# Experts' products from fp16 halves instead of fp32r halves, with scales found on the chip

### Which function is being tuned?

```python
# x: [2, 2048, 512]; w1: [8, 512, 2048]; w2: [8, 2048, 512]; K = 1024
x = x + tanh(g_xattn[0]) * xattn(layernorm(x), ctx, W_kv, b_kv, W_o, b_o)
xf = layernorm(x).reshape(-1, h)
scores = softmax(xf @ router_w + router_b)
G, idx = top_k(scores.T, K)                       # per expert
toks = xf[idx]                                    # [8, 1024, 512]
h1 = relu(einsum('ekh,ehf->ekf', toks, w1) + b1[:, None, :])
eo = einsum('ekf,efh->ekh', h1, w2) + b2[:, None, :]
y = zeros_like(xf).at[idx.reshape(-1)].add((eo * G[..., None]).reshape(-1, h))
x = x + tanh(g_ffn[0]) * y
```

### What does the change do?

Weights, tokens and hidden values become pairs of fp16 halves (`F32R` to `F16` in `weights_hi`, `weights_lo`, `tokens_hi`, `tokens_lo`, `hidden_hi`, `hidden_lo`). Each is multiplied by a power of two first. For the weights the power comes from the expert's largest magnitude: the expert's w1 and w2 are loaded a second time, in 16 transfers of 512 KB through two buffers, and VectorE reduces each to a maximum. This is done for expert 0 in the last attention blocks and for expert e + 1 in steps 0 to 15 of expert e. The maxima go across partitions by three TensorE transposes, ten short VectorE steps and one small product (steps 16 to 18). VectorE, not GpSimd, now makes the weights' low halves, and ScalarE makes each high half in two operations. `raw` has four buffers. The next expert's high halves begin at step 20 instead of 18.

```diff
-RING = 2
+RING = 4
+SCAN = 1024
+SCANS = D * F // (P * SCAN)
# attention, VectorE and loads of expert 0's scans (g is the block of the loop)
+        SCAN_AT = {BLKS - 2: (1, 3, 13, 15), BLKS - 1: (1, 3, 9, 11, 13, 15), BLKS: (1, 3, 5, 7, 13, 15)}
+        SCAN_LOADS = {BLKS - 2: (2, 2, 2), BLKS - 1: (2, 2, 2), BLKS: (2, 2, 0)}
...
# experts
-        wh = sb("weights_hi", [P, FC, 2 * D], F32R)
-        wl = sb("weights_lo", [P, FC, 2 * D], F32R)
+        wh = sb("weights_hi", [P, FC, 2 * D], F16)
+        wl = sb("weights_lo", [P, FC, 2 * D], F16)
...
-        EARLY = FC - 2
+        SCALE_AT = (FC, FC + 1, FC + 2)
+        SPLIT_AT = FC + 4
+        EARLY = STEPS - SPLIT_AT
+        LOW_EARLY = EARLY - 1
...
+            def load_scan(e, n):
+                count = e * (2 * SCANS) + n
+                waits(sp, (s_small, 32), (scan_free, count - 1))
+                sp.dma_start(scan[:, n % 2, :], weights_view(io, n // SCANS, e)[:, n % SCANS * SCAN:(n % SCANS + 1) * SCAN])\
+                    .then_inc(s_scan[n % 2], 16)
...
-            with sp.Fori(0, E) as e:
+            def expert(e, last, first=False):
+                scans = iter(range(2 * SCANS))
                 for c in range(FC):
                     load(e, c)
                     if c == EARLY:
                         load_b2(e)
+                    if first and c >= 2 * LEAD + RING - 1:
+                        for n in islice(scans, 2 if c == 2 * LEAD + RING - 1 else 1):
+                            load_scan(e + 1, n)
+                if not last:
+                    for n in scans:
+                        load_scan(e + 1, n)
...
# ScalarE
-                act.activation(wh[:, c, :], raw[:, c % RING, :], ACT.Copy).then_inc(w_hi, 1)
+                if c == 0:
+                    act.wait_ge(scl_ready, e + 1)
+                for z in range(2):
+                    half = slice(z * D, (z + 1) * D)
+                    done = act.activation(wh[:, c, half], raw[:, c % RING, half], ACT.Copy, scale=scl[:, z, 0:1])
+                done.then_inc(w_hi, 1)
...
# VectorE
+            def split_low(e, c):
+                dve.wait_ge(w_hi, e * FC + c + 1)
+                for z in range(2):
+                    half = slice(z * D, (z + 1) * D)
+                    done = dve.scalar_tensor_tensor(wl[:, c, half], raw[:, c % RING, half], scl[:, z, 0:1], wh[:, c, half],
+                                                    ALU.mult, ALU.subtract)
+                done.then_inc(w_lo, 1)
...
+            def scan_weights(e, n):
+                dve.wait_ge(s_scan[n % 2], e * (SCANS * 16) + (n // 2 + 1) * 16)
+                dve.tensor_reduce(wmax[:, n // SCANS, n % SCANS:n % SCANS + 1], scan[:, n % 2, :], AX.X, ALU.max,
+                                  apply_absolute_value=True).then_inc(scan_free, 1)
...
             def expert(e, last, first=False):
                 for s in range(STEPS):
                     # split_hidden(s + 1) first, as before
+                    if first and 2 * LEAD + s < FC:
+                        split_low(e, 2 * LEAD + s)
+                    if s < FC - LOW_EARLY and not first:
+                        split_low(e, LOW_EARLY + s)
+                    if s >= SPLIT_AT + 1 and not last:
+                        split_low(e + 1, s - SPLIT_AT - 1)
...
+                    if s < 2 * SCANS and not last:
+                        scan_weights(e + 1, s)
+                    if s in SCALE_AT and not last:
+                        for step in range(*SCALE_STEPS[SCALE_AT.index(s)]):
+                            scale_step(e + 1, step)
...
# TensorE
+                    if s == SCALE_AT[1] and not last:
+                        scale_T(e + 1)      # three transposes of a 128x1 column
+                    if s == SCALE_AT[2] and not last:
+                        scale_all(e + 1)    # one product of 6 columns
```

More of the change, by code:

```diff
@@ L57 @@
 SLOTS = TOPK // P
-RING = 2
+RING = 4
+SCAN = 1024
+SCANS = D * F // (P * SCAN)
+TOKEN_TOP = 9
+WEIGHT_TOP = 13
 STEPS = BLOCKS * FC
@@ L109, in waits, with weights_view @@
         engine.wait_ge(semaphore, value)
+def weights_view(io, which, e):
+    flat = (io["w1"].rearrange("e d f -> (e d f)"), io["w2"].rearrange("e f d -> (e f d)"))[which]
+    return flat.rearrange("(q x) -> q x", x=D * F // P)[bass.ds(e * P, P), :]
 def attention_block(nc, io, keep):
@@ L230, in attention_block @@
         xn2_d = io["xn2_d"]
+        scan, wmax, s_scan, scan_free = keep["scan"], keep["wmax"], keep["s_scan"], keep["scan_free"]
         block = ctx.enter_context(nc.Block())
@@ L352, in store_normed, with load_scans @@
                 sp.dma_start(rows(xn2_d, g), xn2[:, :, :]).then_inc(s_xn2st, 16)
+            scan_loads = iter(range(2 * SCANS))
+            def load_scans(count):
+                for n in islice(scan_loads, count):
+                    at_least(sp, scan_free, n - 1)
+                    sp.dma_start(scan[:, n % 2, :], weights_view(io, n // SCANS, 0)[:, n % SCANS * SCAN:(n % SCANS + 1) * SCAN])\
+                        .then_inc(s_scan[n % 2], 16)
             load_rows(0)
@@ L367, in _ @@
                     load(g + 3)
+                scans = SCAN_LOADS.get(g, (0, 0, 0))
+                load_scans(scans[0])
                 if exists(g - 1):
                     store(g - 1)
+                load_scans(scans[1])
                 if exists(g + 1):
                     stack_maxima(g + 1)
+                load_scans(scans[2])
                 if exists(g - 1):
@@ L812, in _ @@
                             query_moments(g + 2)
+                    if i in SCAN_AT.get(g, ()):
+                        n = sum(len(SCAN_AT[k]) for k in range(BLKS - 2, g)) + SCAN_AT[g].index(i)
+                        dve.wait_ge(s_scan[n % 2], 16 * (n // 2 + 1))
+                        dve.tensor_reduce(wmax[:, n // SCANS, n % SCANS:n % SCANS + 1], scan[:, n % 2, :], AX.X, ALU.max,
+                                          apply_absolute_value=True).then_inc(scan_free, 1)
                     if g == 0 and i == 2:
@@ L1166, in experts_block @@
         cnt = sb("count", [P, E])
+        wtop = sb("weights_max", [P, 3])
+        btop = sb("b1_max", [P, E])
+        top = sb("max_all", [1, 3])
+        powers = sb("powers2", [1, 3, 2])
+        ones_f = sb("ones_row2", [1, P])
+        scl = sb("weight_scales", [P, 3, 2])
+        relu_scale = sb("relu_scale", [P, E])
+        b1s = sb("b1_scaled", [P, E * FC])
+        y_next = sb("result_scale_next", [P, 1])
+        y_scale = sb("result_scale", [P, 1])
+        scan, wmax, s_scan, scan_free = keep["scan"], keep["wmax"], keep["s_scan"], keep["scan_free"]
         picked = carried[:, :, :, :].rearrange("p t k j -> p (t k j)")
@@ L1214, in experts_block @@
         y_full, y_free, y_scaled = sem("results_full"), sem("results_free"), sem("results_scaled")
+        wtop_ready, lanes_full, powers_ready, powers_full, scl_ready = (sem(n) for n in (
+            "weights_max_ready", "max_lanes_full", "powers_ready2", "powers_full2", "weight_scales_ready"))
+        scale_lanes = {0: ptr, 1: pc}
         outr = io["out"].rearrange("b s d -> (b s) d")
@@ L1260, in _ @@
                         load_b2(e)
+                    if first and c >= 2 * LEAD + RING - 1:
[4 more added lines that the diff above has]
+                        load_scan(e + 1, n)
+            expert(0, False, first=True)
+            with sp.Fori(1, E - 1) as e:
+                expert(e, False)
+            expert(E - 1, True)
             for slot in range(TT):
@@ L1268, in _ @@
             order.mark(pool.memset(ones[:, :], 1.0))
+            order.mark(pool.memset(ones_f[:, :], 1.0))
             order.mark(pool.memset(before[:, :], 1.0))
@@ L1309, in scatter, with expert @@
                         compute_op=ALU.add).then_inc(s_scat[t], 16)
-            def expert(e, last, first=False):
+            def expert(e, last):
                 gather(e, 1, 0)
                 gather(e, 1, 1)
-                for c in range(2 * LEAD, 9) if first else (EARLY, EARLY + 1):
-                    split_low(e, c)
                 gather(e, 1, 2)
-                for c in range(9, 11) if first else ():
-                    split_low(e, c)
                 gather(e, 1, 3)
-                for c in range(11, FC) if first else ():
-                    split_low(e, c)
                 scatter(e, 0)
@@ L1325, in expert @@
                     gather(e + 1, 0, 1)
[L1326 to L1331, removed]
+                    gather(e + 1, 0, 2)
+                    gather(e + 1, 0, 3)
                 scatter(e, 1)
@@ L1345, in _ @@
             pool.sem_inc(parts_ready, 1)
-            for c in range(LEAD):
-                split_low(0, c)
             for q in range(TT):
@@ L1353, in _ @@
                     .then_inc(s_first[q], 16)
[L1354 to L1357, removed]
+            with pool.Fori(0, E - 1) as e:
                 expert(e, False)
@@ L1377, in tokens_high @@
```

(87 more changed lines are left out.)

23 lines of the change are left out of this document (10 added, 13 removed).

### Where does the old version spend its time?

The page is one execution under the profiler, slowest core; times in us unless marked ns, Lnnn a source line. Parts: engine busy times, 40 slices in busy tenths (PEclk is TensorE's granted clock), DMA queues, the critical chain, the costliest instruction groups (busy, mean ns, idle before and its releaser), DMA issues.

```text
span 2013.9 us, 28052 instructions
## 1 busy us (share of the span) xinstructions
PE 1842.0 (91%) x10242; PEld 1417.2 (70%) x10242; DVE 813.0 (40%) x1598; ACT 644.1 (32%) x976; POOL 738.3 (37%) x518
## 2 busy tenths in 40 slices
PE   7678888886289999999999999999999999999997
PEld 4245444443168888888888888888888888888885
DVE  4687777654724223323322432242233223323221
ACT  2376666662022231133123213312321231232111
POOL 2166666673053452145034314503430541244011
PEclk8679999988589999999999999999999999999998
DMA  4323333322032333134033313312330441233011
GB/s 154 90 78 117 117 117 117 96 85 85 21 120 74 82 101 75 32 101 114 11 71 104 83 14 106 106 32 60 102 97 1 105 111 42 48 101 82 6 21 21
DMA packets 142424, 156.06 MB, mean 77 GB/s; under 512 B 16554, under 2 KB 94762, under 8 KB 142302
## 3 DMA queue, kind: packets, MB, share of 16 engines
q1 hardware_dynamic: 127966, 120.71, 19.6%
q0 software_dynamic: 14336, 33.56, 8.5%
HBM read 106.89 MB, written 33.55 MB: 70 GB/s over the span
## 4 chain that ended last, share of the span: by engine, by line
PE 72%; DVE 2%; POOL 1%; issue 0%; DMA 0%; ACT 0%; DVEq 0%; POOLq 0%
PE p_hidden L1694 12%; PE p_results L1707 12%; PE p_hidden L1696 12%; PE p_hidden L1695 12%; PE p_results L1709 12%; PE p_results L1708 12%; PE p_tokens_T L1682 1%; PE p_counts L1643 1%; PE p_counts L1662 0%; PE p_counts L1682 0%; DVE carried L1462 0%; DVE gathered L1457 0%; POOL out_rows L1307 0%; DVE gathered L1470 0%; DVE onehot_p L1540 0%
## 5 line engine op out<-in xcount | busy, mean ns | idle before, releaser
L1568 DVE CAST hidden_hi<-hidden 128x512 fp32r<-128x512 f32 x256 | 127.5, 498 | 988.9 <-ACT hidden L1372 988.9
L1372 ACT ACTIVATE hidden<-p_hidden,b_T 128x512 f32<-128x512 f32 x256 | 176.3, 689 | 1042.3 <-PE p_hidden L1696 1042.3
L1291 POOL TENSOR_TENSOR weights_lo<-weights_raw,weights_hi 128x1024 fp32r<-128x1024 f32 x128 | 308.3, 2412 | 334.5 <-ACT weights_hi L1367 334.0
L1707 PE MATMUL p_results<-weights_hi,hidden_hi 128*128 128x512 f32 x1024 | 405.6, 396 | 0.0
L1694 PE MATMUL p_hidden<-tokens_hi,weights_hi 128*128 128x512 f32 x1024 | 400.0, 391 | 1.5 <-DVE tokens_lo L1575 1.5
L1695 PE MATMUL p_hidden<-tokens_lo,weights_hi 128*128 128x512 f32 x1024 | 399.3, 390 | 0.0
L1696 PE MATMUL p_hidden<-tokens_hi,weights_lo 128*128 128x512 f32 x1024 | 399.3, 390 | 0.0
L1709 PE MATMUL p_results<-weights_hi,hidden_lo 128*128 128x512 f32 x1024 | 399.2, 390 | 0.0
L1708 PE MATMUL p_results<-weights_lo,hidden_hi 128*128 128x512 f32 x1024 | 399.0, 390 | 0.0
L1307 POOL DMA_INDIRECT out_rows<-results,index_scatter x64 | 100.3, 1567 | 493.0 <-ACT results L1384 477.3
L420 POOL TENSOR_TENSOR probs<-exps,probs 128x512 f16<-128x512 f32 x160 | 188.9, 1185 | 137.1 <-ACT probs L463 135.3
(11 more groups left out here) (262 smaller groups left out, 1937.6 us busy)
## 6 DMA issues: line engine op xcount, KB each, us to landing
weights_raw<-in_w SPq DMA_DIRECT2D x256, 256.0 KB, 2.9
x_in<-in_x SPq DMA_DIRECT2D x8, 1024.0 KB, 5.4
x_rows<-in_x SPq DMA_DIRECT2D x8, 1024.0 KB, 5.6
q_stack<-q_hi SPq DMA_DIRECT2D x64, 128.0 KB, 2.9
out_rows<-x_rows SPq DMA_DIRECT2D x8, 1024.0 KB, 4.2
normed_rows<-x_normed SPq DMA_DIRECT2D x8, 1024.0 KB, 4.4
q_stack<-q_lo SPq DMA_DIRECT2D x32, 128.0 KB, 2.8
q_stack<-in_wkv SPq DMA_DIRECT2D x4, 512.0 KB, 4.9
```

Of the source, the lines that this page charges most:

```text
L1291: pool.tensor_tensor(wl[:, c, :], raw[:, c % RING, :], wh[:, c, :].bitcast(F32), ALU.subtract).then_inc(w_lo, 1)
L1372: act.activation(hf[:, s % 2, :], p1[:, s % 2, :], ACT.Relu, bias=b1t[:, bass.ds(e * FC + s % FC, 1)]).then_inc(relu_done, 1)
L1568: order.mark(dve.tensor_copy(hh[:, s % 2, :], hf[:, s % 2, :]))
L1707: pe.matmul(py[:, t, :], hh[:, s % 2, tok], wh[:, c, D:2 * D], start=c == 0, stop=False)
```

### What were the times without the change?

| what | value |
|---|---|
| median of 3 executions | 2014.91 us (2014.42 to 2015.76) |
| the profiled execution: its own time | 2015.62 us |
| the profiled execution: its span | 2013.9 us |
| mean granted TensorE clock, share of full speed | 0.955 |
| TensorE busy | 1842.0 us, 91% |
| VectorE busy | 813.0 us, 40% |
| ScalarE busy | 644.1 us, 32% |
| GpSimd busy | 738.3 us, 37% |
| bytes moved by DMA | 156.06 MB, mean 77 GB/s |

### Faster or slower?

Change in run time: +0.91%.

The changed kernel takes 2034.03 us (median of 4 executions, 2030.4 to 2038.41); the kernel before, with a fourth execution, 2015.34 us. The ratio is 1.0091, 95% interval 1.0067 to 1.0115: slower by 0.9%. The profiled execution took 2030.4 us, its span is 2028.5 us, 14.6 us longer than before.

A forecast was written before the change was run, and what follows sets the result against it. TensorE was taken to bound the kernel in the experts' stage. The terms summed as 2015 - 63 + 15 + 6 + 5 + 2 = 1980 us; 1976 us was forecast for a possibly milder scan wait, range 1954 to 1999.

The forecast's parts named there:

- fp16 products: Experts' stage, TensorE: 6144 products of 512 columns start about 10.2 ns sooner each than with fp32r, saving about 63 us.
- transposes, scale product and the like: TensorE, per expert: three transposes and a product at one interval each, 4 x 0.227 x 7, adding 6 us.
- first scan of an expert comes late: Step 0 of six experts: transfer issued behind the last weight load, next hidden half 2 to 3 us late, +15 us.
- scans in attention: Last attention blocks: sixteen scans on VectorE, which is 50 to 70% busy there, adding 5 us.
- search: Top-k search: the scale's steps placed there add 2 us.
- milder scan wait: Step 0 of each expert: VectorE's wait may be shorter than priced, so 1976 us was said instead of 1980.
- VectorE's added work fits into the steps: Experts' steps of 5.2 us: VectorE holds 1.2 + 1.4 + 1.3 us, up to 5 us; mostly fits, not at step 0.
- The strongest way to slower: Experts' stage: in-order waits recur in most of 16 steps, 3 us each, about +250 us, 2200 us; slower overall 0.06.

### Why was the prediction wrong?

Forecast were 1976 us (1954 to 1999) and a faster kernel; measured were 2034.0 us, slower. **The main cause: at step 0 of six of the eight experts VectorE waits, in program order, 12.6 us for the first scan's transfer (a scan loads 512 KB of the next expert's weights and takes their maximum), TensorE stands 9.4 us for the hidden half that VectorE has not made, and resumes at half clock. With only the first two of these transfers per expert issued earlier the kernel took 1963.8 us, 70 us less.**

From the first expert product to the end the spans of the profiled executions give 1447.5 us before, 1376.8 us with fp16 alone, 1381.5 us with all of the change and its first scans issued early, and 1451.5 us with the change as it is. The terms:

| term | forecast | measured in the spans |
|---|---|---|
| fp16 products | -63 us | -70.7 us (1376.8 - 1447.5) |
| transposes, scale product and the like | +6 us | +4.7 us (1381.5 - 1376.8) |
| first scan of an expert comes late | +15 us | +70.0 us (1451.5 - 1381.5) |
| scans in attention | +5 us | +8.5 us (500.7 - 492.2) |
| search | +2 us | -2.0 us (61.5 - 63.5) |
| first tokens of expert 0 | none | +4.1 us (14.8 - 10.7) |
| sum | -35 us | +14.6 us |

The forecast took another 4 us off its sum, for a milder scan wait; the wait was harder.

- **The gain from fp16: right, a little too small.** The step took the interval between starts as the price, 227 ns before and about 217 ns after. With only the types changed the kernel took 1945.1 us, 69.7 us less; the interval fell from 226.7 to 215.9 ns and the distance between experts from 179.1 to 170.2 us. 6144 products at 10.8 ns are 66 us; what gives the rest was not looked into. A weight load took 188 ns in fp32r and 98 ns in fp16. For the interval the Trainium skill, "TensorE: Matmul & The Clock Gate", section "Back-to-back issue gap", gives N / 2.4 + 2.5 ns for an isolated product, which is 215.8 ns for 512 columns, and about 131 ns per product for a stream of weight loads and products. The fp16 trace is such a stream, and its 215.9 ns agree with the first figure and not with the second.
- **The late scan: the place and the mechanism were right, the size was not. This is the step that failed.** The prediction said that the first scan of an expert is issued behind the last weight load, that a 512 KB transfer lands after 4.9 us, and that the next hidden half comes "about 2 to 3 us late", +15 us for six experts; measured were +70 us. In the stall whose rows were read, the scan was issued 1.9 us after the low half, its transfer landed after 10.6 us (10.3 to 11.1 us in the six stalls), VectorE could spare 3.0 us, and TensorE stood 9.5 us. With 4.9 us in place of 10.6 the same rows give 3.8 us of standing. So of the 11.6 us that a stall cost (experts are 182.5 us apart with it and 170.9 us without) 2.5 us were foreseen, some 1.3 us are the time to the issue and VectorE's margin, some 5.7 us the landing, and some 2 us the clock and what follows: the first 3.1 us of products after the pause ran at 1.2 GHz, about 1.5 us lost, and the sum had no term for that. The 4.9 us were the median of another transfer, in another stage. The trace of the kernel before had a sign: its 256 KB weight transfers landed after 2.6 to 7.1 us, with medians of 2.8 and 3.0 us. At the moment of the stall weight loads, two scans and scatters were issued within some 7 us, and the DMA engines were full: share 1.09, and 331 GB/s in the worst 5 us.
- **That the stall is VectorE's order, and not the slow transfer or the bytes, was shown from three sides.** With the transfers issued as late as before but the reductions two steps later, the longest transfer still took 10.7 us, and the kernel 1963.9 us. With no scan transfers in the experts' stage at all it took 1962.8 us. With the first two of each expert issued early, 1963.8 us.
- **What makes the transfer slow: settled in part.** The load of b2, the second bias, stands in the load queue before three weight loads and waits for the expert before to finish, so that they all start together with the scatters. With it moved behind them the kernel took 2024.9 us, 9 us less, and the wait was still 11.6 us. That the second scan, the last weight load and the scatters make up the rest is read from the full DMA engines only, and stays open.
- **VectorE's added work fits into the steps: right.** All low halves and reductions were there in the kernel of 1963.8 us, and its experts were 170.9 us apart, against 170.2 us without any of them.
- **The strongest way to slower, scans waited for in most steps (+250 us): wrong.** Only 6 of 112 scans were waited for, 12.6 us each and not 3 us. A few long waits were enough.
- **Scans in attention: the right sign, too small.** Without them (and with the first scans of the other experts early) the kernel took 1952.1 us, 11.8 us less than with them. In the trace VectorE waits 2.65 us for a scan just before the last norm, on which TensorE's last transposes of the stage wait; so VectorE is on the path there, although its mean busy share was 50 to 70%. These 16 transfers landed after 3.5 to 7.3 us (median 4.7 us). How much is the added work and how much the waits (4.8 us in two) was not separated.
- **The search: forecast 2 us longer, measured 2.0 us shorter.** The scale's steps are in it (61.5 us, against 63.5 us before and 63.1 us with the types alone). Why it is shorter was not looked into.
- **The first tokens of expert 0 were left out of the sum.** In the changed kernel the first product starts 14.8 us after the index list, not 10.7 us. In the trace the gathers of the first tokens land while four weight loads and two scans, released by VectorE's low halves, are issued. The scans are not the cause: without any scan transfer in the experts' stage the time was 14.6 us. With the types alone it was 10.8 us, so it comes with VectorE's low halves or the weight loads that they release; which of them was not tested.

### What carries over to other kernels?

When a transfer is added to an engine that works in program order, ask for its first use after each turn of the outer loop: when is it issued, what does the queue hold before it, and what else moves then; price it by the longest landings in the trace, not by a median. A stall of TensorE can cost more than its length: here 11.6 us for 9.4 us of standing, part of it by the clock that fell meanwhile. Put the wait behind the work that TensorE needs next, or issue the transfer some steps earlier. Either was worth 70 us here, and turned a change that lost 0.9% into one that gains 2.5%.

### What did the runs show of the hardware that was not expected?

- The same 512 KB transfer from the same line took 3.4 to 11.5 us (median 3.6 us); one that took 10.6 us ran mostly at a DMA share of 1.09.
- fp32r products of 512 columns start 226.7 ns apart at full clock, fp16 ones 215.9 ns.
- After a pause of TensorE of 9.5 us the granted clock was 0.55 over the first 3.5 us of work and 1.00 after; in the pause it had fallen to 0.50 (1.2 GHz of 2.4 GHz).
- 59 MB read a second time in the experts' stage, beside the 164 MB that the kernel moves without them, had no measurable price once the first transfers came in time: 1963.8 us with them, 1962.8 us without.
